# Talking-heads attention on Trainium2: the values product in fp32 over two key blocks of 83 and 82, eight heads to an output

**Profiler page.** The page is one execution under the profiler, slowest core; times in us unless marked ns, Lnnn a source line. Parts: engine busy times, 40 slices in busy tenths (PEclk is TensorE's granted clock), DMA queues, the critical chain, the costliest instruction groups (busy, mean ns, idle before and its releaser), DMA issues. The chain is left out here.

```text
span 2733.8 us, 64723 instructions
## 1 busy us (share of the span) xinstructions
PE 2655.0 (97%) x21632; PEld 2565.0 (94%) x21632; DVE 2018.8 (74%) x5986; ACT 1357.1 (50%) x4367; POOL 866.5 (32%) x1888
## 2 busy tenths in 40 slices
PE   8699999999999999999999999789999999999998
PEld 7599999999999999999999999679999999999997
DVE  4687787787787787787787787576676767666764
ACT  2366666666666666666666666533333333333331
POOL 2354454454454454554554554300000000000000
PEclk9799999999999999999999999899999999999999
DMA  5011000000000000000000000011110100110100
GB/s 158 10 36 56 17 13 15 17 13 15 17 13 15 17 13 15 17 13 15 16 13 15 16 13 15 23 24 26 26 31 19 31 24 26 30 26 24 27 19 24
DMA packets 83043, 64.97 MB, mean 24 GB/s; under 512 B 7882, under 2 KB 82586, under 8 KB 82978
## 3 DMA queue, kind: packets, MB, share of 16 engines
q1 hardware_dynamic: 81922, 63.06, 8.6%
q0 software_dynamic: 1056, 1.07, 0.1%
HBM read 46.06 MB, written 18.04 MB: 23 GB/s over the span
## 5 line engine op out<-in xcount | busy, mean ns | idle before, releaser
L496 ACT ACTIVATE at_ex<-at_bank,at_shift 120x165 f32<-120x165 f32 x1088 | 419.0, 393 | 255.7 <-POOL at_shift L423 252.3
L668 PE MATMUL at_bank<-co_kron,at_ex 121*128 121x120 f32 (+1 forms) x4352 | 527.9, 270 | 0.0
L668 PEld LDWEIGHTS at_bank<-co_kron,at_ex 121*128 121x128 f32 (+1 forms) x4352 | 500.9, 180 | 0.0
L657 PE MATMUL at_bank<-at_kt,at_qg 128*120 128x166 f32 x2176 | 491.4, 307 | 6.4 <-DVE at_qg_r L626 5.8
L658 PE MATMUL at_bank<-at_kt_r,at_qg_r 128*120 128x166 f32 x2176 | 485.6, 305 | 0.0
L904 ACT ACTIVATE ex_act_g<-ex_bank 128x480 f32<-128x480 f32 x264 | 150.8, 571 | 610.0 <-PE ex_bank L94 610.0
L429 POOL TENSOR_TENSOR at_ex<-at_ex,at_scale 120x495 f32<-120x495 f32 (+1 forms) x384 | 371.0, 966 | 156.5 <-DVE at_scale L576 156.5
L1027 DVE TENSOR_TENSOR ex_hid<-ex_act_g,ex_bank 128x480 f32<-128x480 f32 x264 | 171.5, 650 | 265.2 <-ACT ex_act_g L904 264.7
L658 PEld LDWEIGHTS at_bank<-at_kt_r,at_qg_r 128*120 128x120 f32 x2176 | 353.6, 184 | 0.0
L594 DVE TENSOR_TENSOR at_a_lo<-at_bank,at_a_hi 128x360 fp32r<-128x360 f32 (+1 forms) x384 | 189.2, 493 | 216.1 <-ACT at_a_r L508 215.8
L657 PEld LDWEIGHTS at_bank<-at_kt,at_qg 128*120 128x120 f32 x2176 | 340.2, 184 | 7.4 <-DVE at_qg_r L626 6.4
(11 more groups left out here) (218 smaller groups left out, 7010.9 us busy)
## 6 DMA issues: line engine op xcount, KB each, us to landing
ex_h<-h_scratch SPq DMA_DIRECT2D x22, 360.0 KB, 3.9
ex_hres<-h_scratch SPq DMA_DIRECT2D x22, 360.0 KB, 3.9
out<-ex_y SPq DMA_DIRECT2D x88, 90.0 KB, 1.7
em_x<-in_xT SPq DMA_DIRECT2D x32, 216.0 KB, 2.6
at_tok<-in_txt SPq DMA_DIRECT2D x64, 96.0 KB
at_res<-in_txt SPq DMA_DIRECT2D x64, 96.0 KB
h_scratch<-at_hout SPq DMA_DIRECT2D x64, 96.0 KB
at_tok<-h_scratch SPq DMA_DIRECT2D x64, 27.8 KB
```

The costliest lines, as they stand in the source:

```text
L496: last = act.activation(ex[0:HQ, j % EX, k, :], ps_s[b][0:HQ, k * SE:k * SE + S], ACT.Exp, bias=shift[:, b, k:k + 1], accum_out=total[:, b ...
L657: pe.matmul(out, qg[:, pa, t * HQ:(t + 1) * HQ], kt[:, pa, :], start=True, stop=False)
L668: last = pe.matmul(bank_[0:rows, n * HQ:(n + 1) * HQ], ex[0:HQ + 1, j % EX, n, cols], kron[:], start=True, stop=True)
```

**Old kernel.**

| | before |
|---|---|
| median of three runs | 2737.37 us |
| profiled execution, its own time | 2735.62 us |
| profiled execution, span | 2733.8 us |
| TensorE matmul busy (share of the span) | 2655.0 us (97%) |
| VectorE busy | 2018.8 us (74%) |
| ScalarE busy | 1357.1 us (50%) |
| GpSimd busy | 866.5 us (32%) |
| granted TensorE clock, mean | 0.986 |

**Reference program.**

```python
# per image: S = 165 tokens, D = 192, H = 12 heads, dh = 16
h = concatenate([tokens of the image (37), txt (128)], axis=1)
x = layernorm(h)
q, k, v = (x @ Wqkv + bqkv).reshape(B, S, 3, H, dh).transpose(2, 0, 3, 1, 4)
attn = einsum('bhqd,bhkd->bhqk', q * scale, k)
attn = einsum('bhqk,hg->bgqk', attn, Wl) + bl       # heads mixed
attn = softmax(attn, axis=-1)
attn = einsum('bhqk,hg->bgqk', attn, Ww) + bw       # heads mixed again
out = einsum('bhqk,bhkd->bqhd', attn, v).reshape(B, S, D)
h = h + out @ Wproj + bproj
h = h + experts(layernorm(h))                       # not touched
```

**Change tried.** The mixed probabilities and the values are kept in fp32 and no longer in halves. The 165 keys are cut into blocks of 83 and 82 in place of 128 and 37. A head's 16 columns stand in a window of 128 columns, so eight heads (and then the other four) add up in one output of 128 rows, and a head takes two fp32 products in place of five fp32r ones. All twelve heads are done in slot 4. ScalarE copies the first key block of a group to SBUF and VectorE the second; the subtractions that made the low halves go, on VectorE and on GpSimd. The attention's output is taken from PSUM in two pieces in place of three.

```diff
-HB = DR // DH
-VW = DR
+VW = 128
+HB = VW // DH
+KB = -(-S // 2)
+KEYS = (slice(0, KB), slice(KB, S))
...
-        vz_hi, vz_lo = sb("vz_hi", [NT, VZ], F32R), sb("vz_lo", [NT, VZ], F32R)
-        vz_r2, vz_rlo = sb("vz_r2", [128, VZ], F32R), sb("vz_rlo", [128, VZ], F32R)
+        vz = sb("vz", [KB, 2, VZ])
-        a_hi, a_lo = sb("a_hi", [NT, 2, H * SQ], F32R), sb("a_lo", [NT, 2, H * SQ], F32R)
-        a_r = sb("a_r", [128, 2, H * SQ], F32R)
+        am = sb("am", [KB, 2, 2, H * SQ])
... GpSimd, slot 1
-                    pool.tensor_tensor(win(vz_lo, 0, NT), src, f(win(vz_hi, 0, NT)), ALU.subtract).then_inc(s_vz, 1)
-                    pool.tensor_tensor(win(vz_rlo, 0, NC), src_r, f(win(vz_r2, 0, NC)), ALU.subtract).then_inc(s_vz, 1)
... ScalarE, every slot, then slot 1
-                    act.activation(mixed(a_hi[:, pn, :], ja), mix_bank(ps_m[ja % 2], ja, 0, NT), ACT.Copy).then_inc(s_ahi, 1)
-                    act.activation(mixed(a_r[0:NC, pn, :], ja), mix_bank(ps_mr[ja % 2], ja, HALF, HALF + NC), ACT.Copy
-                                   ).then_inc(s_ahi, 1)
+                    act.activation(mixed(am[:, pn, 0, :], ja), mix_bank(ps_m[0][ja % 2], ja, 0, KB), ACT.Copy).then_inc(s_a0, 1)
-                    for k, dst in enumerate((o[0][0:DR, 0:S], o[0][DR:DM, 0:S], o[2][0:DR, 0:S])):
-                        act.activation(dst, ps_o[0:DR, k * SE:k * SE + S], ACT.Copy).then_inc(s_ohi, 1)
+                    act.activation(o[0][:, 0:S], ps_o[:, 0:S], ACT.Copy).then_inc(s_ohi, 1)
+                    act.activation(o[2][0:DR, 0:S], ps_o[0:DR, SE:SE + S], ACT.Copy).then_inc(s_ohi, 1)
... VectorE, every slot
-                    dve.tensor_tensor(mixed(a_lo[:, pn, :], ja), mix_bank(ps_m[ja % 2], ja, 0, NT),
-                                      f(mixed(a_hi[:, pn, :], ja)), ALU.subtract).then_inc(s_alo, 1)
-                    dve.tensor_tensor(mixed(a_r[64:64 + NC, pn, :], ja), mix_bank(ps_mr[ja % 2], ja, HALF, HALF + NC),
-                                      f(mixed(a_r[0:NC, pn, :], ja)), ALU.subtract).then_inc(s_alo, 1)
+                    dve.tensor_copy(mixed(am[0:S - KB, pn, 1, :], ja), mix_bank(ps_m[1][ja % 2], ja, 0, S - KB)
+                                    ).then_inc(s_a1, 1)
... TensorE
-                for bank_, rows, cols in ((ps_m[b], NT, slice(0, NT)), (ps_mr[b], HALF + NC, slice(NT - HALF, S))):
+                for bank_, keys in zip(ps_m, KEYS):
...
-                    pe.matmul(out, vz_hi[:, w], a_hi[:, pa, c], start=(gg == 0), stop=False)
-                    pe.matmul(out, vz_lo[:, w], a_hi[:, pa, c], start=False, stop=False)
-                    pe.matmul(out, vz_hi[:, w], a_lo[:, pa, c], start=False, stop=False)
-                    pe.matmul(out, vz_r2[0:64 + NC, w], a_r[0:64 + NC, pa, c], start=False, stop=False)
-                    last = pe.matmul(out, vz_rlo[0:64 + NC, w], a_r[0:64 + NC, pa, c], start=False,
-                                     stop=(gg == HB - 1))
+                for heads, at in ((range(0, HB), 0), (range(HB, H), SE)):
+                    for g in heads:
+                        off = g * VW + VW - DH * (g - heads[0] + 1)
+                        for k, keys in enumerate(KEYS):
+                            rows = keys.stop - keys.start
+                            last = pe.matmul(ps_o[:, at:at + SE], vz[0:rows, k, off:off + VW],
+                                             am[0:rows, pa, k, g * SQ:g * SQ + SE], start=(g == heads[0] and k == 0),
+                                             stop=(g == heads[-1] and k == 1))
...
-                if j == 0 and has(i - 2):
-                    values(i - 2, pa, range(9, H)).then_inc(s_av, 1)
-                    product(pe, ps_q[0:NT, 0:D], x, wv, slice(0, NT), slice(0, D), True)
-                    product(pe, ps_q[0:NC, D:2 * D], x, wv, slice(NT, S), slice(0, D), True).then_inc(s_vmm, 1)
+                    product(pe, ps_q[0:KB, 0:D], x, wv, slice(0, KB), slice(0, D), True)
+                    product(pe, ps_q[0:KB, D:2 * D], x, wv, slice(KB, SE), slice(0, D), True).then_inc(s_vmm, 1)
-                if j in (3, 4) and has(i - 1):
-                    values(i - 1, 1 - pa, range(0, 3) if j == 3 else range(3, 9))
+                    values(1 - pa).then_inc(s_av, 1)
```

More of the change, by code:

```diff
@@ L277, in attention @@
         bank = [ctx.enter_context(nc.psum_tensor(f"at_bank{n}", [128, 512], F32)) for n in range(8)]
-        ps_s, ps_m, ps_mr, ps_q, ps_o = bank[0:2], bank[2:4], bank[4:6], bank[6], bank[7]
+        ps_s, ps_m, ps_q, ps_o = bank[0:2], (bank[2:4], bank[4:6]), bank[6], bank[7]
         c = const
@@ L295, in attention @@
         qg, qg_r = sb("qg", [DM, 2, H * SQ]), sb("qg_r", [2 * DR, 2, H * SQ])
-        v = sb("v", [128, 2, 2, D])
-        vz_hi, vz_lo = sb("vz_hi", [NT, VZ], F32R), sb("vz_lo", [NT, VZ], F32R)
-        vz_r2, vz_rlo = sb("vz_r2", [128, VZ], F32R), sb("vz_rlo", [128, VZ], F32R)
+        v = sb("v", [KB, 2, 2, D])
+        vz = sb("vz", [KB, 2, VZ])
         neg_max, lifted, shift = (sb(n, [HQ, 2, GROUP]) for n in ("neg_max", "lifted", "shift"))
@@ L312, in attention @@
         s_t, s_xhi, s_xlo = sem("t"), sem("xhi"), sem("xlo")
-        s_qk, s_k, s_q, s_vmm, s_v, s_vz, s_vzc = (
-            sem(n) for n in ("qk", "k", "q", "vmm", "v", "vz", "vzc"))
+        s_qk, s_k, s_q, s_vmm, s_v, s_vz = (
+            sem(n) for n in ("qk", "k", "q", "vmm", "v", "vz"))
         s_qg = sem("qg")
@@ L318, in attention @@
             sem(n) for n in ("s", "max", "lift", "shift", "exp", "scale", "norm"))
-        s_m, s_ahi, s_alo, s_av, s_ohi, s_olo, s_pr, s_resb, s_h1 = (
-            sem(n) for n in ("m", "ahi", "alo", "av", "ohi", "olo", "pr", "resb", "h1"))
+        s_m, s_a0, s_a1, s_av, s_ohi, s_olo, s_pr, s_resb, s_h1 = (
+            sem(n) for n in ("m", "a0", "a1", "av", "ohi", "olo", "pr", "resb", "h1"))
         def has(i):
@@ L326, in par, with win @@
             return u % 2
-        def win(t, a, b):
-            return t[a:b, VW - DH:].rearrange("p (g w) -> p g w", w=VW)[:, :, 0:DH]
+        def win(t):
+            return t[:, :, VW - DH:].rearrange("p b (g w) -> p b g w", w=VW)[:, :, :, 0:DH]
         def head(ap, g):
@@ L412, in _ @@
             pool.memset(eps[:], EPS).then_inc(s_zero, 1)
-            assert len(zeroed) + 3 + 6 == N_ZERO
+            assert len(zeroed) + 3 + 2 == N_ZERO
             pool.wait_ge(s_zero, N_ZERO)
@@ L432, in slot @@
             def slot(i, u, j):
-                pa = par(u)
                 n, _, jp = ago(i, u, j, 1)
@@ L517, in slot @@
                     act.wait_ge(s_v, 2 * i)
[L518 to L522, removed]
+                    for k in range(2):
+                        act.activation(win(vz)[:, k], v[:, 1 - pa, k, :].rearrange("p (g d) -> p g d", d=DH), ACT.Copy
+                                       ).then_inc(s_vz, 1)
                 if j == 4 and has(i + 2):
@@ L548, in _ @@
             dve.memset(ex[96:128, :, :, :], 1.0).then_inc(s_zero, 1)
-            for t in (vz_hi, vz_lo, vz_r2, vz_rlo, a_r):
-                dve.memset(f(t[:]), 0.0).then_inc(s_zero, 1)
+            dve.memset(vz[:], 0.0).then_inc(s_zero, 1)
             dve.tensor_scalar(wls[:], wl_in[:], DH ** -0.5, None, ALU.mult).then_inc(s_prep, 1)
@@ L592, in slot @@
                 if has(n):
-                    dve.wait_ge(s_ahi, 2 * (GROUPS * n + ja) + 2)
-                    dve.tensor_tensor(mixed(a_lo[:, pn, :], ja), mix_bank(ps_m[ja % 2], ja, 0, NT),
-                                      f(mixed(a_hi[:, pn, :], ja)), ALU.subtract).then_inc(s_alo, 1)
-                    dve.tensor_tensor(mixed(a_r[64:64 + NC, pn, :], ja), mix_bank(ps_mr[ja % 2], ja, HALF, HALF + NC),
-                                      f(mixed(a_r[0:NC, pn, :], ja)), ALU.subtract).then_inc(s_alo, 1)
+                    dve.wait_ge(s_m, GROUPS * n + ja + 1)
+                    if ja == 0:
+                        wait(dve, s_av, n - 1)
+                    dve.tensor_copy(mixed(am[0:S - KB, pn, 1, :], ja), mix_bank(ps_m[1][ja % 2], ja, 0, S - KB)
+                                    ).then_inc(s_a1, 1)
                 if j == 1 and has(i - 2):
[L599 to L602, removed]
+                    dve.wait_ge(s_ohi, 2 * (i - 1))
+                    dve.tensor_tensor(o[1][:, 0:S], ps_o[:, 0:S], f(o[0][:, 0:S]), ALU.subtract).then_inc(s_olo, 1)
+                    dve.tensor_tensor(o[2][DR:, 0:S], ps_o[0:DR, SE:SE + S], f(o[2][0:DR, 0:S]), ALU.subtract
+                                      ).then_inc(s_olo, 1)
                 if j == 2 and has(i + 1):
@@ L605, in slot @@
                     wait(dve, s_vz, 2 * i)
-                    dve.tensor_tensor(v[:, 1 - pa, 0, :], ps_q[:, 0:D], bv[:], ALU.add).then_inc(s_v, 1)
-                    dve.tensor_tensor(v[0:NC, 1 - pa, 1, :], ps_q[0:NC, D:2 * D], bv[0:NC, :], ALU.add).then_inc(s_v, 1)
+                    for k in range(2):
```

(38 more changed lines are left out.)

**Effect.** The kernel now needs 3.6% more time.

| | before | after |
|---|---|---|
| median of four runs | 2737.03 us | 2834.45 us |
| range | 2734.54 to 2738.78 | 2831.3 to 2839.01 |
| profiled execution, its own time | 2735.62 us | 2839.01 us |
| profiled execution, span | 2733.8 us | 2837.2 us |
| TensorE matmul busy | 2655.0 us (97%) | 2766.8 us (98%) |

The kernel became slower: the ratio after to before is 1.0358, with a 95% interval of 1.034 to 1.0376. That is 97.4 us between the medians, where 116 us was forecast (2853 us, from 2834 to 2880), so the time lies 0.45 us inside the lower edge of the range. VectorE lost 232 us of work and ScalarE 232 us, and none of it shows in the time.

A forecast was written before the change was run, and what follows sets the result against it. TensorE was taken to bound the attention stage: 24 fp32 values matmuls at 0.283 us make 6.79 us per image against 4.94, 1.85 us more, 118 us over 64 images, with the mixing unchanged. It predicted 2853 us, range 2834 to 2880.

The forecast's parts named there:

- Bound by TensorE, other engines buy nothing: Attention stage: TensorE hardly waits, so work added to its queue adds time and work taken from VectorE, ScalarE, GpSimd buys nothing.
- The price of the new product, taken from the logits matmuls at 0.283 us: Values product: 24 fp32 matmuls priced like 166-column logits matmuls, 6.79 us per image against 4.94 us before.
- The rival, 0.200 us a matmul for fewer rows: Values product: 83-row weights run at the mixing's pace, 24 take 4.80 us, about 2728 us; faster by over 0.2%: chance 0.03.
- Little waiting from the uneven slots: Slots 0 and 3 lose values blocks, slot 4 gets a long one; other engines have less work, so only little waiting.
- The mixing keeps its count and columns, so it stays as it was: Mixing matmuls ahead of the values product: same count and columns, so no change in time was expected.
- weights 128 wide do not hold fp32 back: Mixing: six matmuls of 120 columns take 1.20 us, 0.200 us each, so time was taken to go by columns.
- 1.85: Values product: forecast extra time in us per image, 6.79 us in place of 4.94.
- The value projection, "a few us": Value projection: two weights of 83 in place of 128 and 37 may give back a few us over the stage.
- The forecast's 118 us: Values product: the 1.85 us more per image, taken over 64 images.
- fewer key rows shorten nothing: Key blocks of 83 and 82: matmul time goes by columns, so fewer key rows were expected to save no time.

**Why the prediction was right, and where it missed.**

**The main cause is shown.** The kernel became 97.4 us slower (2737.03 to 2834.45 us) because TensorE bounds the attention, and the twelve heads' values product takes 6.81 us of it per image in fp32 where the fp32r products of halves took 4.94 us. 24 fp32 matmuls replace 60 fp32r ones, but each costs 0.284 us, 3.6 times the 0.079 us of an fp32r matmul with weights 64 wide. With the same 24 matmuls in fp32r (the parts that need the low halves left out) the block fell to 2.73 us and the kernel to 2572.5 us, 261.9 us less. The price fits the Trainium skill, "FP8 and Floating Point Precision", TensorE Precision Notes, by which true fp32 is four passes through the array. If a pass takes one column a cycle at the full clock of 2.4 GHz, four times 166 columns would be 0.277 us, an estimate from that page; the trace has 0.284.

**Bound by TensorE, other engines buy nothing: right.** VectorE lost 232 us of work, ScalarE 232 us and GpSimd 71 us. TensorE's waits in the stage came to 5.5 us before and to about 3 after.

**The price of the new product, taken from the logits matmuls at 0.283 us: right.** 6.79 us was forecast for the block of 24, 6.81 was measured. The rival, 0.200 us a matmul for fewer rows, did not come; with key blocks of 100 and 65 rows in place of 83 and 82 the block takes the same 6.81 us and the kernel 2832.7 us.

**Little waiting from the uneven slots: right.** With the heads put back into three slots, as before the change, the kernel took 2835.2 us against 2834.45 with all of them in one.

**"The mixing keeps its count and columns, so it stays as it was": wrong.** This is the step that failed, and it is a small term. It rested on the reading that weights 128 wide do not hold fp32 back, drawn from one mixing of six matmuls that took 1.20 us, just the time of its columns, ahead of an fp32r block. In the same image of the kernel before, the mixing ahead of the logits takes 1.31 us, to 1005.50:

```profile
1004.19 1.48 PE L668 MATMUL at_bank<-co_kron,at_ex 121*128 121x120 f32 x12
```

With the mixing's weights made as wide as before, and nothing else changed, the kernel took 2850.7 us, so the cut from 128 and 101 columns to 83 and 82 had given back 16.3 us. A mixing ahead of the logits in slot 5 goes from 1.31 us to 1.23 by it.

The Trainium skill, "TensorE: Matmul & The Clock Gate", LDWEIGHTS (loading the stationary operand), gives a weight load the number of its columns divided by 1.2 in ns. An estimate from that page is 0.107 us for 128 columns and 0.069 for 83. The spacing of fp32r matmuls agrees: with weights 128 wide they stand 0.112 us apart, with 166 columns as with 192. The records of the loads themselves are longer, and there only the difference agrees, 40 ns where the page gives 38. In the rows of the kernel after, the figures behind the bar are busy us and the mean ns of one:

```profile
L669 PEld LDWEIGHTS at_bank<-at_am,at_vz 82*128 82x128 f32 x1468 | 246.0, 192 | 0.0
L658 PEld LDWEIGHTS at_bank<-co_kron,at_ex 121*83 121x83 f32 x2056 | 239.8, 152 | 0.0
```

The likely reading, argued and not tested apart: half an fp32 matmul of 120 columns lasts about 0.100 us and cannot hide the wide load; half of one with 166 columns lasts 0.142 us and can. So the price of the values matmul was right and the mixing's was not.

Net, little of this reached the sum. Before, three mixings an image stood ahead of an fp32r values block, whose first matmul starts about 0.07 us earlier (1.21 us where 1.28 is measured ahead of an fp32 block with the same weights) and whose second comes 0.15 us behind it in place of 0.08, so the time stood in the values' 4.94 us. Row by row the six mixings went from 6.90 to 6.83 us an image, 4 us in 64 images. The mixing and the values together moved by +1.80 us an image, from 11.84 to 13.64, in place of 1.85.

**The value projection, "a few us": right in sign and size.** It went from 1.07 to 0.96 us, 7 us in 64 images. The forecast's 118 us hold no term for it, and 2853 us leaves 2 us for it.

**Not foreseen: a shorter start.** VectorE no longer zeroes a tile of 128 x 4080 elements (3.46 us) before the stage may begin. TensorE's first wait went from 19.3 to 15.4 us, and the first output of the stage came 7.9 us earlier in all. Some 4 us of this are the zeroing. Another 3.4 us, an estimate, are the clock: from 100 to 140 us the granted clock was 0.92 and 0.91 before, so about 6.8 us at 1.2 GHz and not 2.4, and 1.00 after. In the 20 us ahead of that TensorE had been busy for 8.2 us before and for 12.4 after.

The sum in the profiled pair: 109.0 us between the first and the last output, less 7.9 at the start, plus 2.3 behind it, 103.4 us. Of the 109.0 us, 101.4 are the 62 images ahead of the last, about 1.64 us each, and 7.6 lie in the last image, which ran at a mean granted clock of 0.52 after and 0.83 before. Most of that part is the clock's and not the price of the product: in the kernel with the mixing's weights wide the last two outputs lie 11.0 us apart, not 17.9. The forecast's 118 us of values alone, less the projection (7), the mixing (4) and the start (8), are 99 us, near the 97.4 us between the medians; the 6 us up to 103.4 are within the spread of the runs after the change (2831.3 to 2839.0). The measured time lies 0.45 us above the lower edge of the range, and the largest of the terms that brought it there, the start, was not foreseen, so it is in part luck that it still lies inside.

**What the even key blocks are worth.** The forecast gave them no price ("fewer key rows shorten nothing"). Set back to the sizes of before in the fp32 kernel, blocks of 128 and 37 took 3491.2 us, 657 us more: each of the 24 matmuls then stood 0.478 us from the next, with 0.18 us of idle time ahead of its weight load, and the mean granted clock was 0.923 in place of 0.984.

**What to carry to other kernels.**

Count the passes and not the instructions: 24 fp32 matmuls are dearer than 60 fp32r ones as soon as TensorE is the engine that never waits, and then work taken from the others is worth nothing. Price a matmul twice, by its moving columns times passes and by the columns of its weights, and take the larger as a first estimate; a single block read from the timeline can hide the second. Before cutting a contraction into uneven fp32 blocks, measure the cut: 128 beside 37 rows cost 657 us here, 100 beside 65 and 83 beside 82 cost nothing.

**What the runs showed of the hardware.**

- Alternating fp32 matmuls of 128 and 37 rows stand 0.478 us apart, those of 83 and 82 or of 100 and 65 rows 0.284. The profile shows it as idle time of the weight load, 0.18 us, released by "issue", ahead of each matmul of the block with 37 rows in it. The Trainium skill, "TensorEngine Tiling (Array Packing)", Key Properties, states that changing the tiling mode drains TensorE; the trace agrees, if a block of 37 rows is run in a smaller mode, which no record names.
- Values windows of 64 columns in place of 128 made the fp32 kernel 24.1 us slower. Where its fp32 weights of 64 columns meet weights of 82 or more, about 0.1 us is lost each way, and the weight load behind the block sits idle for 0.23 us. In the kernel before, with fp32r blocks of 64 columns at the same places, a mixing ahead of one takes 1.21 us, no more than ahead of an fp32r block 128 wide (1.20).
- With key blocks of 128 and 37 rows the mean granted clock was 0.923, against 0.984 with 83 and 82. TensorE's matmul records leave no idle time in either kernel from 200 to 1600 us. Between 200 and 2480 us the clock fell 42 times from 2.4 to 1.2 GHz, every time inside a values block, where each weight load has its 0.18 us gap: in one such block (1265.30 to 1278.03 us) the granted clock was 1.00 up to 1275 us and 0.51 in the 5 us behind. In the kernel with 83 and 82 rows, without these gaps, it was 1.00 from 180 to 1600 us. The 413 us at the lower level make 207 of the 657 us, an estimate, beside the 438 us that the images cost at a granted clock of 1.00. Why it fell in some of the blocks and not in others stays open.
